# Second norm, first batch's z and the z sums placed on other engines, between output projection and expert layer

**Profile.** One profiled execution on the slowest core, in us unless ns is written; L12 is line 12 of the kernel. 1 busy time (PEld: TensorE's weight loads), 2 busy tenths in 40 slices (PEclk: granted clock), 3 DMA queues, 4 the chain that ended last, 5 costly groups with the idle time before them and its releaser, 6 DMA issues.

```text
span 2043.9 us, 37475 instructions
## 1 busy us (share of the span) xinstructions
PE 2005.0 (98%) x13956; PEld 1598.7 (78%) x13956; DVE 1573.0 (77%) x2496; ACT 1271.7 (62%) x2295; POOL 1075.0 (53%) x1034
## 2 busy tenths in 40 slices
PE   9999989999999999999999999889999999999999
PEld 8888877777777777777777777677887887887887
DVE  6444559999999999999999994566767767767773
ACT  3322259999999999999999994343443434443441
POOL 1121237878778787877878785662342324315221
PEclk9999999999999999999999999999999999999999
DMA  8665677655565665556566544962253253234223
GB/s 301 214 229 200 215 237 196 178 139 150 151 173 150 180 182 138 147 155 172 151 176 184 142 100 152 350 209 103 63 174 114 69 180 93 83 118 156 84 72 114
DMA packets 151460, 326.50 MB, mean 160 GB/s; under 512 B 15602, under 2 KB 48370, under 8 KB 149234
## 3 DMA queue, kind: packets, MB, share of 16 engines
q1 hardware_dynamic: 119666, 264.34, 44.6%
q10 hardware_dynamic: 31616, 59.77, 7.9%
HBM read 248.56 MB, written 75.50 MB: 159 GB/s over the span
## 4 chain that ended last, share of the span: by engine, by line
PE 89%; DVE 5%; POOL 2%; DMA 2%; ACT 2%; issue 1%; SPq 0%; DVEq 0%; ACTq 0%; POOLq 0%
PE bank L1483 22%; PE bank L1640 14%; PE bank L1665 12%; PE bank L1380 12%; PE bank L1395 12%; PE bank L1501 12%; PE bank L1560 3%; DVE zop L1174 2%; DVE w_lo L1219 1%; DMA z_raw_first<-z_scr 1%; PE bank L1437 1%; POOL z L632 1%; DMA w_raw<-W 1%; PE bank L1579 0%; DMA xin<-x 0%
## 5 line engine op out<-in xcount | busy, mean ns | idle before, releaser
L1069 DVE CUSTOM_DVE_ANT_0 xs<-bank,bias_sb 128x1024 f32<-128x1024 f32 x512 | 609.8, 1220 | 30.3 <-PE bank L1395 29.8
L707 ACT ACTIVATE xs<-xs,exp_bias 128x1024 f32<-128x1024 f32 x512 | 582.8, 1146 | 13.4 <-DVE exp_bias L1069 13.4
L573 POOL TENSOR_SCALAR xs<-xs,inv_sum 128x1024 f32<-128x1024 f32 x512 | 570.7, 1128 | 25.2
L1483 PEld LDWEIGHTS bank<-ident,xs 128*128 128x128 f32 x4096 | 468.8, 141 | 104.5 <-issue 44.3
L1483 PE MATMUL bank<-ident,xs 128*128 128x128 f32 x4096 | 537.4, 274 | 6.7 <-ACT probsT L671 4.5
L1130 DVE COPY probsT<-bank 128x512 f32<-128x512 f32 x512 | 334.5, 685 | 23.4 <-PE bank L1483 23.4
L1395 PE MATMUL bank<-pack 128*128 128x512 f32 x1024 | 347.6, 430 | 0.1
L671 ACT ACTIVATE probsT<-bank 128x512 f32<-128x512 f32 x512 | 290.5, 595 | 75.5 <-PE bank L1483 66.6
L569 POOL TENSOR_TENSOR inv_sum<-row_sum,minus_one 128x2 f32<-128x2 f32 x256 | 179.1, 700 | 220.8 <-ACT xs L707 220.8
L1501 PE MATMUL bank<-probsT,v_sb 128*32 128x256 f32 x4096 | 247.3, 382 | 0.0
L1501 PEld LDWEIGHTS bank<-probsT,v_sb 128*32 128x32 f32 x4096 | 120.1, 109 | 87.6 <-issue 21.3
(11 more groups left out here) (147 smaller groups left out, 3185.1 us busy)
## 6 DMA issues: line engine op xcount, KB each, us to landing
bias_sb<-bias SPq DMA_DIRECT2D x128, 512.0 KB, 5.6
pack<-q_scr SPq DMA_DIRECT2D x128, 256.0 KB, 5.9
pack<-k_scr SPq DMA_DIRECT2D x128, 256.0 KB, 6.6
w_raw<-W SPq DMA_DIRECT2D x128, 256.0 KB, 2.8
k_scr<-qk_out ACTq DMA_DIRECT2D x32, 512.0 KB, 3.7
q_scr<-qk_out ACTq DMA_DIRECT2D x32, 512.0 KB, 7.6
w_raw<-W1c SPq DMA_DIRECT2D x32, 512.0 KB, 3.7
xin<-x SPq DMA_DIRECT2D x8, 1024.0 KB, 7.6
```

The costliest lines, as they stand in the source:

```text
L573: pool.tensor_scalar(xs[:, k, :], xs[:, k, :], inv_sum[:, k:k + 1], 0.0, ALU.mult, ALU.add).then_inc(normalised, 1)
L707: act.activation(xs[:, i, :], xs[:, i, :], ACT.Exp, bias=exp_bias[:, i:i + 1], scale=-1.0, accum_out=row_sum[:, i:i + 1]).then_inc(exp_rea ...
L1069: dve.tensor_tensor_reduce(out=xs[:, j % NX, :], in0=scores_bank(j), in1=bias_sb[:, qt, :], scale=-INV_SCALE, scalar=3.4e38, op0=ALU.add, ...
L1483: last = pe.transpose(bank[:, pT_bank(h3, j, half), k * P:(k + 1) * P], xs[:, j % NX, kt * P:(kt + 1) * P], ident[:, :])
```

**Timings so far.**

| what | us |
|---|---|
| median of 3 runs | 2048.74 (2048.11 to 2049.26) |
| the profiled execution's own time | 2045.69 |
| its span | 2043.9 |
| TensorE busy | 2005.0 (98%) |
| VectorE busy | 1573.0 (77%) |
| ScalarE busy | 1271.7 (62%) |
| GpSimd busy | 1075.0 (53%) |

**Task.**

```python
def _L0_xattn_ref(x_q, x_kv, position_bias, W_q, W_kv, W_proj):
    ...
    attn = jnp.einsum('bhqd,bhkd->bhqk', q, k)
    attn = attn + position_bias
    attn = attn / SCALE
    attn = jax.nn.softmax(attn, axis=-1)
    y = jnp.einsum('bhqk,bhkd->bhqd', attn, v)
    y = y.transpose(0, 2, 1, 3).reshape(B, Tq, C)
    return y @ W_proj

def _L0_ffn_ref(x, Wr, br, W1, b1, W2, b2):
    ...
    scores = jnp.einsum('bh,he->be', x.mean(axis=1), Wr) + br
    top1 = jnp.argmax(scores, axis=-1)
    w1 = W1[top1]
    c1 = b1[top1]
    w2 = W2[top1]
    c2 = b2[top1]
    h = jax.nn.relu(jnp.einsum('bnh,bhf->bnf', x, w1) + c1[:, None, :])
    out = jnp.einsum('bnf,bfh->bnh', h, w2) + c2[:, None, :]
    return out
x = x + jnp.tanh(g_xattn[0]) * _L0_xattn_ref(_layernorm(x, axis=-1), ctx_1024, L0_xattn_position_bias, L0_xattn_W_q, L0_xattn_W_kv, L0_xattn_W_proj)
x = x + jnp.tanh(g_ffn[0]) * _L0_ffn_ref(_layernorm(x, axis=-1), L0_ffn_Wr, L0_ffn_br, L0_ffn_W1, L0_ffn_b1, L0_ffn_W2, L0_ffn_b2)
```

**Modification.**

1. z of the first batch (t = 0, 1) is written from the transposes straight into `z_raw(0, t)`; it is neither stored to memory nor loaded. Its sums and splits are made some tiles earlier (from t = 3 on).
2. The second norm's scaling and shift of x1 (four instructions of 128x512 per tile) is done by ScalarE (`normalise_x1`), not GpSimd; it stands in ScalarE's order behind the splitting of y for two tiles on.
3. The z sums of the later batches are formed by VectorE (`z_sum_of`), not GpSimd, and VectorE adds the bias to the second half of each batch's x1.
4. The order inside the experts' first phases: the transposes of the last tile's z come after `form(0, 6)`, the last batch's router after `form(1, 4)` in bank 7; the splits of W1 and W2 (`wa_*`, `w2_*`) are placed elsewhere in the first phase; `s4` of the weight sums is formed apart.
5. At the border between the q, k, v products and the heads: the last query product is begun after `scores(0, 7)` and its last quarter (three matmuls) is done after the first transposes of head 0; batch 2's `pack` is loaded when its own stores are done.

```diff
-        ROUTE_BANK = (7, 7, 7, 0)
+        ROUTE_BANK = (7, 7, 7, 7)
...
             def load_z(b, u):
                 t = HB * b + u
-                sp.wait_ge(z_stored[u], 16 * (b + 1))
+                sp.wait_ge(z_stored[u], 16 * b)
...
-            load_z(0, 0)
-            load_z(0, 1)
...
-                for j in range(TT):
-                    last = pool.tensor_scalar(z2[:, j, :], x1[:, u, j, :], rstd[:, j:j + 1], shift[:, j:j + 1],
-                                              ALU.mult, ALU.add)
-                last.then_inc(z2_ready, 1)
...
-                if b + 1 < B:
-                    z_sums(b + 1)
-                bias_x1(b, 1)
...
+            def normalise_x1(t):
+                wait_count(act, z2T_ready, CT * t)
+                if t == 0:
+
+                    act.wait_ge(pT_ready, 2 * ALL)
+                act.wait_ge(shift_ready, 2 * t + 2)
+                for j in range(TT):
+                    last = act.activation(z2[:, j, :], x1[:, t % HB, j, :], ACT.Identity, bias=shift[:, j:j + 1],
+                                          scale=rstd[:, j:j + 1])
+                last.then_inc(z2_ready, 1)
+
             def take_z2(t, ct):
                 act.wait_ge(z2T_ready, CT * t + ct + 1)
-                act.activation(z2T[:, t % HB, ct, :], bank[:, z2T_bank(t, ct), :], ACT.Copy,
+
+                to = z_raw(0, t)[:, ct, :] if t < HB else z2T[:, t % HB, ct, :]
+                act.activation(to, bank[:, z2T_bank(t, ct), :], ACT.Copy,
                                accum_out=z_sum[:, ct, t // HB, t % HB:t % HB + 1]).then_inc(z2T_taken, 1)
...
                 if t + 2 < NT:
                     y_hi_of(t + 2)
-                wait_count(act, z_stored[t % HB], 16 * (t // HB))
+                normalise_x1(t)
+                wait_count(act, z_stored[t % HB], 16 * (t // HB - 1))
                 for ct in range(CT):
                     take_z2(t, ct)
-                store_z2(t)
-                for k in {NT - 5: (0, 3), NT - 4: (1, 2), NT - 3: (4, 5), NT - 2: (6,)}.get(t, ()):
+                if t >= HB:
+                    store_z2(t)
+                for k in {2: (0, 3), 3: (1, 2), 4: (4, 5), 5: (6,)}.get(t, ()):
                     z_hi_of(0, k)
...
+                    if p == 0:
+                        wa_hi_of(g + 1)
                     h_hi(g, "22")
-                    wa_hi_of(g + 1)
-                    w2_hi_of(b, 2 * p)
-                    w2_hi_of(b, 2 * p + 1)
+                    if p:
+                        wa_hi_of(g + 1)
+                        w2_hi_of(b, 2 * p)
+                        w2_hi_of(b, 2 * p + 1)
...
-                    for i in {(NT - 4, 0): (1,), (NT - 4, 1): (3,), (NT - 3, 2): (2,), (NT - 2, 1): (4,)}.get((t, j), ()):
-                        first_z_sum(i)
-                    for k in {(NT - 3, 0): (0,), (NT - 3, 1): (3,), (NT - 2, 0): (1,), (NT - 2, 2): (2,),
-                              (NT - 1, 0): (4,), (NT - 1, 1): (5,)}.get((t, j), ()):
+                    for i in {(3, 1): (1,), (3, 2): (3,), (4, 2): (2,), (5, 2): (4,)}.get((t, j), ()):
+                        z_sum_of(0, i)
+                    for k in {(4, 0): (0,), (4, 1): (3,), (5, 1): (1,), (6, 0): (2,), (6, 1): (4,), (6, 2): (5,),
+                              (7, 0): (6,)}.get((t, j), ()):
                         z_lo_of(0, k)
...
+                    if m == NF + 13:
+                        bias_x1(b)
                     if b + 1 < B:
-                        i = m - (NF + 8)
-                        if 0 <= i < NPROD:
-                            z_lo_of(b + 1, ORDER[i])
-                        if i == NPROD - 1:
+                        for what, k in {6: ((z_sum_of, 1), (z_sum_of, 3)), 7: ((z_lo_of, 0), (z_lo_of, 3), (z_sum_of, 2)),
+                                        8: ((z_lo_of, 1),), 9: ((z_sum_of, 4), (z_lo_of, 2)), 10: ((z_lo_of, 4),),
+                                        11: ((z_lo_of, 5),), 12: ((z_lo_of, 6),)}.get(m - NF, ()):
+                            what(b + 1, k)
+                        if m == NF + 12:
                             wb_lo_of(NP * (b + 1))
...
                     for ot in range(CT):
-                        product(t, 2 * CT + ot, lambda a, ct: w_q[a][:, ct, ot * P:(ot + 1) * P],
-                                lambda m, ct: zs[m][:, ct, :])
-                        if seam:
+                        if seam and ot == CT - 1:
                             scores(0, 4 + ot)
+                            last_query(range(0, 3))
+                        else:
+                            product(t, 2 * CT + ot, lambda a, ct: w_q[a][:, ct, ot * P:(ot + 1) * P],
+                                    lambda m, ct: zs[m][:, ct, :])
+                            if seam:
+                                scores(0, 4 + ot)
...
+                    if h == 0 and g == 1:
+                        last_query(range(3, CT))
                     turn(h, h3, t - 7, 1)
...
                     for k in range(4):
                         form(g, k)
-                        if g == 1 and k == 1:
-                            router(B - 1)
                     if p:
                         result(b, 0, 2 * p - 2)
                         result(b, 0, 2 * p - 1)
                     form(g, 4)
+                    if g == 1:
+                        router(B - 1)
+                    form(g, 5)
+                    form(g, 6)
                     if g == 0:
 
                         for ct in range(CT):
                             z2_transposes(NT - 1, ct)
-                    form(g, 5)
-                    form(g, 6)
```

More of the change, by code:

```diff
@@ L365, in first_head @@
                 load_v(0, 1)
-                for i in range(4):
-                    sp.wait_ge(qk_stored[i], 16 * 2 * NT)
-                sp.wait_ge(v_stored, 16 * B)
                 for b in (2, 3):
+                    for i in (2 * b - 4, 2 * b - 3):
+                        sp.wait_ge(qk_stored[i], 16 * 2 * NT)
                     load_pack(0, b)
+                    sp.wait_ge(v_stored, 16 * B)
                     load_v(0, b)
@@ L586, in y_lo_of @@
                 pool.wait_ge(y_hi_ready, t)
-                pool.tensor_tensor(y_hl[:, u, 1, :, :], y[:, u, :, :], raw(y_hl[:, u, 0, :, :]), ALU.subtract
-                                   ).then_inc(y_lo_ready, 1)
+                for ct in range(CT):
+                    last = pool.tensor_tensor(y_hl[:, u, 1, ct, :], y[:, u, ct, :], raw(y_hl[:, u, 0, ct, :]), ALU.subtract)
+                last.then_inc(y_lo_ready, 1)
             def weight_sums(g):
@@ L594, in weight_sums @@
                 wait_count(pool, wa_lo_ready, 2 * g)
-                s1, s2, s3, s4 = (w_sum[:, i, :] for i in range(4))
+                s1, s2, s3 = (w_sum[:, i, :] for i in range(3))
                 pool.tensor_tensor(s1, w_raw_of(g, 1, 0), w_raw_of(g, 1, 1), ALU.add).then_inc(w_sum_ready, 1)
@@ L599, in weight_sums, with last_weight_sum @@
                 pool.tensor_tensor(s2, s1, w_raw_of(g, 0, 0), ALU.subtract).then_inc(w_sum_ready, 1)
+            def last_weight_sum(g):
+                if g >= PAIRS:
+                    return
                 wait_count(pool, wb_lo_ready, 2 * g)
                 pool.wait_ge(w_sum_ready, 4 * g + 3)
[L602 to L615, removed]
+                pool.tensor_tensor(w_sum[:, 3, :], w_raw_of(g, 0, 1), w_sum[:, 2 - 1, :], ALU.subtract
+                                   ).then_inc(w_sum_ready, 1)
             y_lo_of(1)
@@ L620, in _ @@
                 pool.wait_ge(eps3_added, t + 1)
+                wait_count(pool, z2_ready, t)
                 pool.tensor_tensor(rstd[:, :], var_eps[:, :], minus_half[:, :], ALU.pow).then_inc(rstd3_ready, 1)
@@ L638, in _, with bias_x1 @@
                     weight_sums(0)
+                    last_weight_sum(0)
+                if t == NT - 2:
+                    weight_sums(1)
             pool.wait_ge(gate4_ready, 1)
[L642 to L653, removed]
+            def bias_x1(b):
+                pool.wait_ge(b2_loaded, 16 * (b + 1))
+                if b == 0:
+                    pool.wait_ge(y_lo_ready, NT - 1)
+                wait_count(pool, x1_biased, HB * b)
+                pool.tensor_tensor(b2_gated[:, :], b2_sb[:, :], gate_t4.broadcast_to([P, D]), ALU.mult
+                                   ).then_inc(b2_ready, 1)
+                pool.wait_ge(b2_ready, b + 1)
+                pool.wait_ge(x1_loaded, 16 * (HB * b + 1))
                 for j in range(TT):
@@ L659, in _ @@
                 for p in range(NP):
-                    weight_sums(NP * b + p + 1)
+                    if b or p:
+                        weight_sums(NP * b + p + 1)
+                    last_weight_sum(NP * b + p + 1)
                     if p == NP // 2:
-                        bias_x1(b, 0)
-                if b + 1 < B:
-                    z_sums(b + 1)
-                bias_x1(b, 1)
+                        bias_x1(b)
         @block.scalar
@@ L746, in qkv @@
```

(105 more changed lines are left out.)

11 lines of the change are left out of this document (3 added, 8 removed).

**Forecast.** TensorE was taken as busy nearly throughout, so only its gaps and slowed stretches could be won. Gains of 9 + 3 + 2 + 3 + 1 + 3 = 21 us, less 2, took 2048.7 to about 2030 us, 8 in 10 between 2021 and 2040.

**After the run.** The edit saved 1.5% of the run time.

| what | before, us | after, us |
|---|---|---|
| median of 4 runs | 2048.96 (2048.11 to 2049.26) | 2017.75 (2016.92 to 2018.69) |
| ratio | 1 | 0.9848, 95% interval 0.9831 to 0.9866 |
| span of the profiled execution | 2043.9 | 2014.9 |
| TensorE busy | 2005.0 | 1997.6 |
| VectorE busy | 1573.0 | 1567.7 |

The kernel is 31.2 us faster; the two traces differ by 29.0 us. TensorE's idle time fell from 38.9 to 17.3 us (span less busy), its busy time by 7.4 us with the same number of matmuls: those that ran at the lower clock or behind a wait have shorter records now. VectorE was given four sums for each of three batches and a bias addition for each of four, and is still busy for 5.3 us less.

What follows compares the result with a forecast made beforehand.

Steps and rivals of the forecast that it cites:

- the borders between experts: Between experts, GpSimd's latency and two ScalarE copies ahead of the first hidden tile leave the path: 1 us at each of three.
- the border at the first head: Last query product split and finished inside the first head: the 4.5 us wait for transposed probabilities loses about 1 us.
- new small waits: Deduction from the summed gains for small waits the change would newly cause: 2 us.
- 9 us of waits for the norm: Projection stage: z kept on chip and normalisation on ScalarE bring back about 9 of TensorE's 10.1 us of waits.
- 3 us of clock: Projection stage: 3 us back from the lowered granted clock behind the longest wait for the second norm.
- 2 us of waits for x1: Projection stage: 2 us back from TensorE's smaller waits for x1.
- Last router: Last router matmul moves a phase later, which should hide its choice: 3 of the 3.4 us wait back.
- The way to the other side: ScalarE's in-order y splitting, waiting for loads, delays each tile's norm 2 to 3 us; full VectorE could stall borders: about 2056 us.

**Why the prediction was wrong.**

The prediction gave 2030 us, with a range of 2021 to 2040 us; measured were 2017.75 us. Direction and main place were right, the size was not: it summed 19 us where the traces differ by 29.0 us. Three terms of its sum failed: the borders between experts, put at 3 us, gave 7.0 us; the border at the first head, put at 1 us, gave 3.8 us; and 2 us were taken off for new small waits. (The medians differ by 31.2 us; the kernel before had medians of 2046.6 and 2047.5 us in two later sets of runs, so some 2 us of that are scatter between runs.)

The main cause of the measured gain is that the projection stage no longer stalls: 14.3 of the 29.0 us. The first batch's z need not be stored and fetched in the midst of it; with the trip through memory and the old places of its sums put back, the projection grew by 9.1 us and the kernel took 2024.52 us. The second norm on ScalarE is the rest; with it back on GpSimd alone the projection grew by 4.7 us and the kernel took 2020.11 us (its first expert's first phases were 2.4 us shorter).

- **Projection: 9 us of waits for the norm, 3 us of clock, 2 us of waits for x1, together 14.** Measured 14.3 us; TensorE's idle time there fell by 10.9 us and its busy time by 3.5 us. Right in size, and in its mechanism: in the kernel before, the load of z held VectorE, then GpSimd's norm (4.99 us) came late. With the trip back VectorE stood 12.2 us for z; the load of y behind the 2 MB of z took 17.53 us to land as well, but the split that waited for it ended within 0.3 us of VectorE's road. One thing was not foreseen: GpSimd's norm cost less by itself (0.5 us of waits) than by delaying the next y's low part (4.9 us of waits against 1.7).
- **Last router: 3 us back.** The first expert's first phases lost 3.9 us, but as the net of two effects of which I saw one. The router's 3.4 us wait, ScalarE's late first hidden tile (2.8 us), the last norm's 1.1 us and the slower matmuls behind them left: with the two splits of W2 moved ahead of the last tile's copies the phases are 33.3 us long, 9.5 us less than before. The change's own order gave 5.6 us of that back: a wait of 3.7 us and a stretch at a granted clock of 0.66.
- **Head border: about 1 us, as only three matmuls are moved far.** Measured 3.8 us; undoing this border alone brought back 3.7 us. This step failed in size: I priced the wait by how many matmuls were moved, not by what ended it. The wait of 3.5 us was for a copy that ScalarE did behind an exponent; the change puts that exponent behind the copies. With the wait went the slow transposes behind it, 2.82 us against 1.31 us for twelve.
- **Expert borders: 1 us each, no more.** Measured 7.0 us over three borders: 2.2, 2.7 and 2.2 us from one expert's second block of W2 products to the next expert's, and none behind the last (137.4 and 137.5 us to the end). This is the largest miss. I read one 20 us slice with 1.1 us idle; the next slice has 0.9 us more of the same border (TensorE waits for the low part of W2 in the first, for ScalarE's first hidden tile in the second), against 0.4 us in both now. Of the 7.0 us, 3.9 us are idle time and 3.1 us are shorter records of the same matmuls. And I took the sums as extra load for a nearly full VectorE. Part of that load was stretch from GpSimd's work: from the second block of W2 products to the end VectorE is busy for 429.4 us now, against 437.6 us before, with 28 instructions more. Putting the sums, the second bias addition and the old places of the splits back cost 4.1 us, with VectorE's splits at 2182 ns instead of 1217 ns. The new order of the splits of W1 and W2 in the first phases brings another 1.8 us at the borders; which part brings the last 1.1 us was not tested.
- **2 us off for new small waits.** The new waits came, but inside terms that are net figures: the long one (5.6 us with its slow stretch) in the first phases, and 2.1 us for VectorE's hidden sums at the borders. The measured terms hold them already, so nothing was left for the deduction.

In sum, of the 10 us that the trace says were missing, 4.0 are the expert borders, 2.8 the head border, 2 the deduction and the last 1.2 the first two lines. The way to the other side that I named, ScalarE standing for a load of y in front of each norm, did not cost: with z on chip TensorE has no wait for the norm at all, though ScalarE waited 6.1 us in all for loads of y. With z through memory TensorE waited for the norm twice, 3.4 us in all.

**What to carry to other kernels.**

Before adding work to an engine that looks full, see whether its instructions are stretched by a neighbour: with the sums and the bias addition on VectorE its total busy time was 1567.7 us, with them on GpSimd 1572.9 us. Price a border between stages by all slices that it touches, by the engine that ends each wait and by the slower matmuls behind it, not by how much work is moved across it. And when in-order engines get a new order, look at each place where a short copy is put behind one that waits for another engine: one such swap was worth 5.6 us here, a fifth of the whole gain.

**What the runs showed of the hardware.**

- VectorE's passes with two inputs in SBUF are slower while GpSimd works: around a border VectorE's subtraction of 128x512 (`w_lo`) took 991 ns on average before and 686 ns after the sums had left GpSimd; of 128x1024, 2179 and 1217 ns. GpSimd's passes spread as well: its low part of y (128x512) took 1.27 to 2.29 us in the changed kernel.
- GpSimd's subtraction of two 128x1024 float32 tiles took 2.4 to 3.1 us around the borders, VectorE's 1.22 us, 2.0 to 2.5 times less. The Trainium skill, page "GPSIMD Engine Reference", section "3.1 Elementwise — side-by-side cycle accounting", gives 1.96 times for 2048 elements; the trace agrees at its lower end.
- ScalarE's norm with a scale and a bias per partition took 802 ns for 128x512, its plain copies of PSUM tiles of that size 594 ns. The Trainium skill, page "ScalarE: Activation LUTs", section "What ACT_TABLE_LOAD costs", says that each such operand adds about 93 ns to 186 ns + 0.833 ns per element; the estimate from it is 799 ns, and the trace agrees.
- Behind waits of 3.5, 3.7 and 6.8 us the mean granted clock was 0.70 (293 to 298 us, kernel before), 0.66 (1365 to 1370 us, changed kernel) and 0.53 (1329 to 1334 us, kernel before), so TensorE worked for part of these stretches at 1.2 GHz, not at 2.4 GHz. Twelve transposes took 2.82 us instead of 1.31 us, twelve projection matmuls 4.58 us instead of 2.77 us, 24 matmuls of the expert 7.05 us instead of 5.44 us: in these groups alone each such wait cost 1.5 to 1.8 us more than the list of waits says.
